# Cross-attention: values written onto their block diagonal by ScalarE and VectorE, scores as two products over 64 rows

**Profile.** The page is one execution under the profiler, slowest core; times in us unless marked ns, Lnnn a source line. Parts: engine busy times, 40 slices in busy tenths (PEclk is TensorE's granted clock), DMA queues, the critical chain, the costliest instruction groups (busy, mean ns, idle before and its releaser), DMA issues. The chain is left out here.

```text
span 1502.2 us, 27612 instructions
## 1 busy us (share of the span) xinstructions
PE 1283.4 (85%) x8876; PEld 1188.4 (79%) x8877; DVE 947.2 (63%) x2057; ACT 710.7 (47%) x1239; POOL 594.7 (40%) x696
## 2 busy tenths in 40 slices
PE   5899999969512999999965999999878999979998
PEld 5889899969412988888855999999867888868877
DVE  4666676758601543333345877777668878788886
ACT  3555555632100334444433666666434444546664
POOL 4122222217574001111125655553034545457776
PEclk9999999985755999999986999999889999989999
DMA  3222222232121022323223334332020000000001
GB/s 87 74 74 74 74 74 74 66 85 57 58 104 70 1 76 85 84 84 84 84 77 57 60 58 65 56 53 40 12 99 1 0 0 0 1 8 29 21 21 35
DMA packets 128538, 81.18 MB, mean 54 GB/s; under 512 B 70474, under 2 KB 120934, under 8 KB 128230
## 3 DMA queue, kind: packets, MB, share of 16 engines
q1 hardware_dynamic: 113968, 60.12, 15.5%
q0 software_dynamic: 11904, 16.82, 5.5%
q10 hardware_dynamic: 2614, 3.57, 0.8%
HBM read 40.94 MB, written 31.53 MB: 48 GB/s over the span
## 5 line engine op out<-in xcount | busy, mean ns | idle before, releaser
L706 PEld LDWEIGHTS PSUM<-s_a_v_diagonal,s_a_prob_t 128*128 128x128 f32 x1280 | 160.4, 195 | 35.5 <-DMA s_a_v_diagonal<-s_a_v 27.4
L706 PE MATMUL PSUM<-s_a_v_diagonal,s_a_prob_t 128*128 128x54 f32 (+2 forms) x1280 | 163.5, 277 | 28.5 <-DMA s_a_v_diagonal<-s_a_v 25.3
L1122 POOL TENSOR_TENSOR s_m_x_hi<-s_m_bias,s_ones 128x128 fp32r<-128x128 f32 x72 | 28.7, 399 | 261.2 <-PE PSUM L1495 185.5
L1640 POOL TENSOR_TENSOR s_f_h_lo<-s_f_h,s_f_h_hi 128x512 fp32r<-128x512 f32 x64 | 86.7, 1363 | 111.9 <-ACT s_f_h_hi L1607 111.8
L582 ACT ACTIVATE s_a_prob_t<-PSUM 128x640 f32<-128x640 f32 x128 | 89.9, 702 | 79.2 <-PE PSUM L692 77.8
L1360 DVE TENSOR_TENSOR s_m_h<-PSUM,s_m_h 128x256 f32<-128x256 f32 x72 | 30.6, 425 | 139.9 <-ACT s_m_h L1166 139.9
L408 DVE TENSOR_REDUCE s_a_row_max<-PSUM 128x8 f32<-128x624 f32 x128 | 102.7, 803 | 25.1 <-PE PSUM L637 21.4
L817 POOL DMA_INDIRECT s_x<-sorted_y,s_slots x60 | 94.2, 1570 | 48.6 <-DMA s_x<-sorted_y,s_slots 33.1
L566 ACT ACTIVATE s_a_prob<-s_a_prob 128x624 f32<-128x624 f32 x128 | 92.4, 724 | 23.6 <-DVE s_a_prob L415 19.3
L415 DVE TENSOR_TENSOR s_a_prob<-PSUM,s_a_row_max 128x624 f32<-128x624 f32 x128 | 100.0, 802 | 2.2
L692 PE MATMUL PSUM<-s_ident,s_a_prob 128*128 128x128 f32 x640 | 92.6, 276 | 2.0 <-ACT s_a_prob L566 2.0
(11 more groups left out here) (295 smaller groups left out, 4384.8 us busy)
## 6 DMA issues: line engine op xcount, KB each, us to landing
s_m_xn<-sorted_x SPq DMA_DIRECT2D x12, 771.0 KB, 5.5
sorted_y<-s_m_xn SPq DMA_DIRECT2D x11, 768.0 KB, 7.0
sorted_x<-s_zeros SPq DMA_DIRECT2D x16, 514.0 KB, 4.2
s_a_kd<-s_a_k_parts SPq DMA_DIRECT2D x256, 19.5 KB
s_x<-x SPq DMA_DIRECT2D x16, 256.0 KB, 3.6
s_moe_raw<-moe_w SPq DMA_DIRECT2D x16, 256.0 KB
y<-s_x SPq DMA_DIRECT2D x16, 256.0 KB, 2.1
s_late_raw<-moe_w SPq DMA_DIRECT2D x11, 256.0 KB, 2.7
```

The costliest lines, as they stand in the source:

```text
L706: last = pe.matmul(a.o_ps[:, first:first + heads, :], a.prob_t[j % 2][:, c, :], a.v_diagonal[b.z][:, j // BT, at:at + heads * VW].rearrang ...
L1640: pool.tensor_tensor(f.h_lo[m % 4][:], f.h[m % 4][:], f.h_hi[m % 4][:].bitcast(F32), ALU.subtract).then_inc(f.h_split, 1)
```

**Timings so far.**

- median of 3 runs: 1501.33 us (1500.12 to 1501.49)
- the profiled execution: 1503.98 us, span 1502.2 us, mean granted clock 0.917
- busy share of the span: TensorE 85%, VectorE 63%, ScalarE 47%, GpSimd 40%
- stage 0 (attention of layer 0): from about 30 to 335 us of the span
- stage 1 (attention of layer 1): from about 805 to 1085 us
- one block in stage 1: 17.26 us (inverse deviation of two blocks, 909.56 and 926.82 us)
- chain that ended last: TensorE 18%, SyncE's queue 14% (L2294 9%, L2288 4%), VectorE 6%
- longest waits of TensorE in the stages: for `v_diagonal` at L706: 25.3 us in 22 waits

**Computes.**

```python
Q = split_heads(layernorm(x) @ Wq + bq)          # 16 heads of 16
K = split_heads(ctx @ Wk + bk)                   # 77 keys
V = split_heads(ctx @ Wv + bv)
scores = einsum('bhnd,bhmd->bhnm', Q, K) / sqrt(16)
scores = where(masked, -inf, scores)
attn = softmax(scores)
out = einsum('bhnm,bhmd->bhnd', attn, V)
x = x + tanh(g) * (merge_heads(out) @ Wp + bp)   # layer 0; layer 1 adds the normalised query instead
```

**Change tried.**

- Keys are laid out as 64 main keys and 16 tail keys (13 real, 3 padding), so a head has 80 columns and eight heads 640. The exponential writes the main part of the heads, two heads to a chunk, into four chunks and the tails of all eight heads into the fifth: two instructions in place of one.
- Values no longer go through `v` and DMAs. The tail keys are repeated in the context, so that the product gives values in all 128 rows; ScalarE copies the main rows onto the diagonal (two instructions), VectorE multiplies the tail rows by a mask of heads onto it (two instructions).
- Keys are one fp32 product in place of three in fp32r.
- The value bias is folded into the output bias once per stage; the output bias leaves the projection and is added by GpSimd to the residual, which in stage 1 also replaces a copy by ScalarE.
- Score products contract over 64 rows (four heads) in place of 128; the two halves go to two PSUM banks and alternate. `kd` holds four heads' columns in place of eight.
- The order of work inside the blocks of VectorE, ScalarE and TensorE is shifted in some places.

```diff
             def spread(a, b):
-                sp.wait_ge(a.kv_done, b.count + 1)
+                sp.wait_ge(a.k_split, b.count + 1)
                 for h in range(HPC):
                     rows = slice(h * HD, (h + 1) * HD)
-                    sp.dma_start(a.kd[b.z][rows, :, :, h, :].bitcast(F32), a.k_parts[b.z][rows].bitcast(F32)).then_inc(a.kd_in[b.z], 16)
-
-                sp.wait_ge(a.x_split, b.count + 1)
-                values = a.v[b.z][:].rearrange("k (m h) n -> k m h n", m=KC)
-                for h, key, keys, c, row in value_pieces():
-                    at = column_of(c) + (h - heads_of(c)[0]) * VW
-                    sp.dma_start(a.v_diagonal[b.z][row:row + keys, :, at:at + VW],
-                                 values[key:key + keys, :, h]).then_inc(a.v_spread[b.z], 16)
+                    sp.dma_start(a.kd[b.z][rows, :, :, h % (HPC // 2), :].bitcast(F32), a.k_parts[b.z][rows].bitcast(F32)).then_inc(a.kd_in[b.z], 16)
...
+            def value_tails(b):            # VectorE
+                after(dve, a.pv_ps, UNITS * (b.count - 1))
+                tails = a.misc[MAIN:P, DIM:2 * DIM].rearrange("p (m h n) -> p m h n", m=KC, n=HD)
+                for half in range(2):
+                    heads = slice(half * HPC // 2, (half + 1) * HPC // 2)
+                    last = dve.tensor_tensor(a.v_diagonal[b.z][half * MAIN:half * MAIN + MAIN, :, 1, heads, 0:HD], tails[:, :, heads, :],
+                                             headmask[MAIN:P, HPC // 2:].unsqueeze(1).unsqueeze(3).broadcast_to([MAIN, KC, HPC // 2, HD]),
+                                             ALU.mult)
+                last.then_inc(a.v_tail, 1)
...
+            def values(b):                 # ScalarE
+                act.wait_ge(a.k_split, b.count + 1)
+                after(act, a.pv_ps, UNITS * (b.count - 1))
...
+                main = a.misc[0:MAIN, DIM:2 * DIM].rearrange("p (m c h n) -> p m c h n", m=KC, h=2, n=HD)
+                for h in range(2):
+                    last = act.activation(a.v_diagonal[b.z][h * MAIN:(h + 1) * MAIN, :, 0, h::2, 0:HD], main[:, :, :, h, :], ACT.Copy)
+                last.then_inc(a.v_main, 1)
...
             def exponential(b, j):
                 act.wait_ge(a.scores_read, UNITS * b.count + j + 1)
-                act.activation(a.prob[j % 2], a.prob[j % 2], ACT.Exp,
+                after(act, a.pt_ps, UNITS * b.count + j - 1)
+                main, tail = a.pairs[j % 2][:, 0:PC - 1, :], a.pairs[j % 2][:, PC - 1, :]
+                act.activation(main.rearrange("p c (h n) -> p (c h) n", h=2), a.prob[j % 2][:, :, 0:MAIN], ACT.Exp, scale=HD ** -0.5)
+                act.activation(tail.rearrange("p (h n) -> p h n", n=TAIL), a.prob[j % 2][:, :, MAIN:], ACT.Exp,
                                scale=HD ** -0.5).then_inc(a.exp_done, 1)
...
             def keys_values(b):            # TensorE
...
                 for m in range(KC):
-                    product(pe, a.misc[:, m * CTXP:(m + 1) * CTXP],
-                            [(a.w_hi[:, WK, k, m * P:(m + 1) * P], a.w_lo[:, WK, k, m * P:(m + 1) * P],
-                              a.ctx_hi[b.z][:, k, :], a.ctx_lo[b.z][:, k, :]) for k in range(KC)])
+                    for k in range(KC):
+                        pe.matmul(a.misc[:, m * CTXP:(m + 1) * CTXP], a.w_raw[:, RAW_K, k * DIM + m * P:k * DIM + (m + 1) * P],
+                                  a.ctx[b.z][:, k, 0:CTXP], start=k == 0, stop=k == KC - 1)
...
             def score(b, j):
...
-                q_hi = a.q_hi[b.z][:, m, qt * P:(qt + 1) * P]
-                q_lo = a.q_lo[b.z][:, m, qt * P:(qt + 1) * P]
-                for c in range(2):
-                    heads = slice(c * HPC // 2, (c + 1) * HPC // 2)
-                    ps = a.scores[:, j % 2, c, 0:HPC // 2 * CTXP].rearrange("p (h n) -> p h n", n=CTXP)
-                    last = product(pe, ps, [(q_hi, q_lo, a.kd_hi[b.z][:, m, heads, :], a.kd_lo[b.z][:, m, heads, :])],
-                                   start=False)
+                queries = (a.q_hi[b.z], a.q_lo[b.z], a.q_hi[b.z])
+                keys = (a.kd_hi[b.z], a.kd_hi[b.z], a.kd_lo[b.z])
+                for i in range(3):
+                    for c in range(2):
+                        rows = slice(c * P // 2, (c + 1) * P // 2)
+                        ps = a.scores[:, j % 2, c, 0:HPC // 2 * CTXP].rearrange("p (h n) -> p h n", n=CTXP)
+                        last = pe.matmul(ps, queries[i][rows, m, qt * P:(qt + 1) * P], keys[i][rows, m],
+                                         start=False, stop=i == 2, skip_group_check=True)
...
             def weigh_values(b, j):
...
-                if j == 0:
-                    pe.wait_ge(a.v_spread[b.z], 16 * PIECES * (b.half + a.base // 2 + 1))
-                for c in range(PC):
-                    first, heads = heads_of(c)
-                    at = column_of(c)
-                    last = pe.matmul(a.o_ps[:, first:first + heads, :], a.prob_t[j % 2][:, c, :],
-                                     a.v_diagonal[b.z][:, j // BT, at:at + heads * VW].rearrange("p (h n) -> p h n", n=VW),
-                                     start=c == 0, stop=c == PC - 1, skip_group_check=True)
+                v = a.v_diagonal[b.z]
+                pe.matmul(a.o_ps[:], a.prob_t[j % 2][:, PC - 1, :], v[:, j // BT, 1], start=True, stop=False, skip_group_check=True)
+                for c in range(PC - 1):
+                    last = pe.matmul(a.o_ps[:, 2 * c:2 * c + 2, :], a.prob_t[j % 2][:, c, :], v[:, j // BT, 0, 2 * c:2 * c + 2],
+                                     start=False, stop=c == PC - 2, skip_group_check=True)
                 last.then_inc(a.pv_ps, 1)
...
             def project(b, ahead):
...
-                    product(pe, ps, [(a.o_hi[:, k, t * P:(t + 1) * P], a.o_lo[:, k, t * P:(t + 1) * P],
-                                      a.w_hi[:, WP, k, :], a.w_lo[:, WP, k, :]) for k in range(KC)], stop=False)
-                    last = pe.matmul(ps, ones_r[:], a.bias_parts[:], start=False, stop=True)
+                    last = product(pe, ps, [(a.o_hi[:, k, t * P:(t + 1) * P], a.o_lo[:, k, t * P:(t + 1) * P],
+                                             a.w_hi[:, WP, k, :], a.w_lo[:, WP, k, :]) for k in range(KC)])
...
+            def add_bias(b):               # GpSimd
+                pool.wait_ge(a.ln_done, b.count + 1)
...
+                bias = a.bias[:].unsqueeze(1).broadcast_to([P, BT, DIM])
+                if a.stage == 0:
+                    pool.tensor_tensor(tiles(b), tiles(b), bias, ALU.add).then_inc(a.ln_kept, 1)
+                else:
+                    pool.tensor_tensor(z_kept[:, bass.ds(BT * b.n, BT), :], a.xn[:], bias, ALU.add).then_inc(a.ln_kept, 1)
```

The order in the block bodies, cut to what moves (VectorE, ScalarE, TensorE):

```diff
                 score_max(b, 0)
+                less_max(b, 0)
                 score_max(b, 1)
-                less_max(b, 0)
+                if behind:
+                    normalise(b.last(), 2)
                 less_max(b, 1)
...
                 exponential(b, 0)
+                if ahead:
+                    keys_rounded(b.next())
                 exponential(b, 1)
-                if ahead:
-                    keys_rounded(b.next())
                 transposed(b, 0)
+                if ahead:
+                    values(b.next())
                 mask_laid(b, 2)
...
                 score(b, 0)
+                if behind:
+                    weigh_values(b.last(), 2)
                 score(b, 1)
                 if behind:
                     transpose_prob(b.last(), 3)
-                    weigh_values(b.last(), 2)
                 if ahead:
                     keys_values(b.next())
                 transpose_prob(b, 0)
                 if behind:
                     weigh_values(b.last(), 3)
+                transpose_prob(b, 1)
                 if ahead:
                     transpose_x(b.next())
-                transpose_prob(b, 1)
                 weigh_values(b, 0)
```

More of the change, by code:

```diff
@@ L18 @@
 CTX = 77
-CTXP = CTX + 1
+MAIN, TAIL = 64, 16
+CTXP = MAIN + TAIL
 HEADS, HD = 16, 16
@@ L28 @@
 PAIRS = HPC * CTXP
-PC = -(-PAIRS // P)
+PC = PAIRS // P
 MT = 4
@@ L63 @@
 COL_T2 = COL_G2 + HC
[L64 to L90, removed]
+COL_BV = COL_T2 + HC
+COLS = COL_BV + 2 * KC
+MAIN_COLS = HPC * VW
 def after(engine, semaphore, value):
@@ L230, in flamingo_kernel @@
             mask_done = sem("a_mask_done")
+            cleared = sem("a_cleared")
             v_ones = sem("a_v_ones")
-            v_spread = [sem(f"a_v_spread{z}") for z in range(2)]
+            v_main = sem("a_v_main")
+            v_tail = sem("a_v_tail")
             ctx_round = sem("a_ctx_round")
@@ new lines, in __init__, with context_part @@
+                self.row_sum = [sb(scope, n + f"row_sum{z}", [P, HPC, 1]) for z in two]
+                sb(scope, n + "gap", [P, 8])
+                def context_part(part, z):
+                    return sb(scope, n + f"ctx_{part}{z}", [P, KC, P], F32R)
+                second = [context_part(part, 1) for part in ("hi", "lo")]
```

(92 more changed lines are left out.)

138 lines of the change are left out of this document (70 added, 68 removed).

**Predicted.** SyncE's issues were taken to bound stage 0 and TensorE stage 1, then TensorE both. Blocks of 15.2 us save 3.1 and 2.1 us over 15 blocks each, 78 us, plus a few from memsets: 1420 us, range 1385 to 1463.

**Effect.** The edit saved 4.1% of the run time.

| | before | after |
|---|---|---|
| median | 1501.41 us (1500.12 to 1502.13) | 1437.72 us (1437.47 to 1447.46) |
| ratio | | 0.9593, 95% interval 0.9552 to 0.9633 |
| span of the profiled execution | 1502.2 us | 1435.7 us |

The change makes the kernel 64 us faster. Three lines of the page of the kernel after: the span, TensorE's and the other engines' busy time, and the chain that ended last.

A forecast was written before the change was run, and what follows sets the result against it.

The forecast's parts named there:

- The first attention is bound by the issues of SyncE's queue, with TensorE close behind.: Kernel before, stage 0: a block costs 18.3 us, value issues 10.35 and key issues 5.16, with TensorE busy 92%.
- The second attention is bound by TensorE.: Kernel before, stage 1: a block takes 17.3 us, with TensorE busy 97% and VectorE 76% at full clock.
- Halves of the scores run side by side and save 1.7 us a block.: TensorE's score products, both attentions: overlapping 64-row products halve the 3.4 us a block, saving 1.7 us.
- Four key products in fp32 cost 0.98 us instead of 1.34.: TensorE's key products, each block: four in fp32 replace twelve, priced from value products, saving 0.36 us.
- A block takes 15.2 us, 14.5 of work and 0.7 of waits.: Both attentions after the change: TensorE's work falls from 16.8 to 14.5 us, and some 0.7 us of waits come on top.
- the sum: TensorE's work per block: 16.8 us less 0.36 for keys, 0.22 for biases and 1.7 for scores, giving 14.5 us.
- halves that do not overlap: Alternative case for the 64-row score products in both attentions: about 16.7 us a block and a time near 1463 us.
- VectorE and ScalarE grow by 0.2 and 1.5 us a block and stay off the path.: Both attentions: VectorE's 12.6 to 13.1 us grows by about 0.2, ScalarE's 10.3 to 11.2 by about 1.5.
- A few microseconds from smaller memsets.: Before the second attention: smaller memsets save a few us beyond the 78 us from the blocks.
- The total of 1420 us: Whole kernel: predicted time 1420 us, range 1385 to 1463; faster 0.94, same 0.02, slower 0.04.

**Why the prediction held in its total and missed in two steps.**

The main cause is the load on SyncE's queue. In the kernel before, twelve issues of value pieces a block, 10.35 us, together with 5.2 us of key issues and the small loads made a block 18.4 us long in the first attention and 17.1 us in the second (290.2 and 270.6 us over about 15.8 blocks). With nothing but those value issues left out after the second block, the kernel took 1463.30 us, 38.9 us less than the 1502.20 us of the kernel before in the same series: 61% of the 63.7 us that the whole change gave. The rest follows from two more runs, each of which adds a part (median; stage lengths and the rest in us from the profiled execution):

| kernel | median | first attention | second attention | rest |
|---|---|---|---|---|
| before | 1501.41 us | 290.2 | 270.6 | 941.4 |
| value issues left out | 1463.30 us | 261.1 | 258.7 | 940.8 |
| the change, with scores over 128 rows | 1453.35 us | 254.4 | 261.5 | 935.2 |
| the whole change | 1437.72 us | 250.1 | 256.3 | 929.3 |

So the queue gave 38 to 39 us; keys in fp32, the biases and the new order of work 10 us net of the work that ScalarE and VectorE took over, which were not told apart; the score products over 64 rows, with the key diagonal of half the size that comes with them, 16 us. These are differences of medians from three series of runs, in which the kernel before took 1501.41, 1501.85 and 1502.20 us, so each is good to a microsecond or two. They also hold in this order alone: put into the kernel before by themselves, the products over 64 rows gave nothing, and they gave 12 us once the value issues were out.

Point by point:

- **The first attention is bound by the issues of SyncE's queue, with TensorE close behind.** Right. Leaving the issues out took the block from 18.4 to 16.4 us, with TensorE busy 99%. Loading the queue again in the kernel after, with twelve issues that nobody waits for, made the block 21.2 us, the time of the queue's issues and the steps between them. So the issuing alone sets the pace, with no one waiting for the data to arrive.
- **The second attention is bound by TensorE.** Wrong; this is the first step that failed. TensorE was busy 97% of its time at the full clock, but the queue was full as well: keys at 901.36 us, values at 906.44, context at 916.98, weights at 917.54, keys again at 918.12. The trace of the kernel before could have told: from 900 to 960 us 93% of the chain of work that ended last lies on SyncE's queue. The score products over 64 rows, put into the kernel before alone, took work from TensorE and gave nothing (ratio 1.0012, 0.9999 to 1.0024), and leaving out the issues took 11.9 us off this stage. TensorE's own work, 16.4 us a block, stood within 5% of the queue's 17.1, so its busy share could not tell the two apart. The forecast for this stage was little hurt by it, as the change emptied the queue too.
- **Halves of the scores run side by side and save 1.7 us a block.** They do run side by side; the saving was mis-sized, and this is the second step that failed. Two products start together, and the groups of the kernel after say the same: 512 products of 358 ns on average would be 183 us in a row, and they cover 90.2 us.

```profile
L708 PE MATMUL PSUM<-s_a_kd,s_a_q_hi 64*128 64x320 f32 x512 | 90.2, 358 | 1.9 <-ACT PSUM L598 1.1 <-DVE s_a_q_lo L370 0.9
...
L708 PE MATMUL PSUM<-s_a_kd,s_a_q_lo 64*128 64x320 f32 x256 | 39.9, 308 | 0.0
```

With the scores put back over 128 rows the two attentions were 4.3 and 5.2 us longer, 0.3 us a block over 31 blocks, not 1.7. Three pairs in place of six products save 0.44 us of a unit, but in the unit looked at the way from 128 rows into the pairs cost 0.09 us more, the first pair 0.10, the last pair up to the next product 0.08 and the fp32 product behind it 0.11; each of the four units of a block goes into the narrow shape and out again. From the last product before the scores to the second one behind, this unit took 1.19 us against 1.25 us, and the four units of a block in the first attention saved 0.06, 0.18, 0.00 and 0.06 us. The Trainium skill, page "TensorEngine Tiling (Array Packing)", section "Key Properties", says that tiles work independently, in parallel, and that a change of the tiling mode drains the engine. The trace agrees with the first, as two products start within 0.01 us of each other, and fits the second, with 0.15 us for a pair once running and 0.25 us for the first one; a drain as such is not seen in it. The other 6 us that the halves brought (935.2 − 929.3) lie outside the attentions, and 4.9 of them are seen where a key diagonal of half the size is cleared. Ahead of the second attention VectorE's two clearings take 2.46 us in place of 4.86. Ahead of the first GpSimd's end at 13.15 us in place of 15.70, and VectorE's two normalising instructions beside them take 1.25 us in place of 3.73; that the clearing holds them up is read from the times alone.
- **Four key products in fp32 cost 0.98 us instead of 1.34.** Right in direction, too small: they take 0.81 us, 0.53 less. The price had been taken from value products, which measured 0.24 us each; a key product takes 0.20.
- **A block takes 15.2 us, 14.5 of work and 0.7 of waits.** It takes 15.9. TensorE's busy time is 15.5 us a block (78.04 of 80 us), 1.0 above the sum: the halves save 1.4 less, while the keys save 0.17 more and the sum had started 0.4 too high, from 16.8 us of work a block where 16.4 was measured with the value issues left out. Its gaps are 0.4 us. With the scores over 128 rows a block took 16.2 us from keys to keys and the kernel 1453.35 us, where the prediction had 16.7 and 1463 for halves that do not overlap.
- **VectorE and ScalarE grow by 0.2 and 1.5 us a block and stay off the path.** They stayed nearly off it, with TensorE busy 97.5% of the time, but both sizes missed. In the first attention VectorE grew by 0.7 us a block, from 12.6 to 13.3 (66.89 of 80 us now), ScalarE by 0.8, from 10.3 to 11.1.
- **A few microseconds from smaller memsets.** 12.1 us came from outside the two attentions, 5.9 of them with the key diagonal of half the size; the other 6 were not looked into.

The total of 1420 us was 18 us too low. In the profiled executions the first attention gave 40.1 us where the sum had 46.5, and the second 14.3 where it had 31.5; the parts outside gave 9 us more than the 3 us allowed for them. That leaves 15 us; the other 3 us are between those spans, which fell by 66.5 us, and the medians, which fell by 63.7. That the total missed by no more is in part luck: the halves alone were put 1.4 us a block too high, 43 us over 31 blocks, and what took more than half of that back, less of TensorE's other work than the sum had and more from outside the attentions, had not been foreseen.

**What to carry to other kernels.**

Add up the issue times of a DMA queue for one round of a loop and hold the sum against the round. A queue whose issues follow one another without a gap can be the bound even where a compute engine is busy 97% of the time, as in the second attention here; work taken from the compute engine then turns into waits. Read the chain of that very stretch, and not only the busy shares, before naming the bound.

Two narrow products that share the array saved half their time here only while they ran: count the changes of shape around them before pricing the saving. Whether more products of one shape in a row would have saved more was not tried.

Twelve small copies inside SBUF took 10.35 us of the issuing queue in every block, while the DMA engines were busy 30% to 39% of the time. Two masked multiplies by VectorE and two copies by ScalarE, engines with room, replaced them.

**What the runs showed of the hardware that was not expected.**

- Products over different halves of the rows overlap even when the program has three of one half ahead of three of the other: both first products start at 196.87 to 196.88 us, and the time of the one run was 1436.58 us, where the halves in turn took 1437.72.
- A DMA of 52 x 2 pieces of 72 bytes from SBUF to a DRAM area held SyncE's queue for 1.06 us (12.71 us for twelve), one of the value pieces from SBUF to SBUF for 0.86 us (10.35 us for twelve).
- A change of TensorE between products over 128 rows and pairs over 64 took back most of what the pairs saved: 0.38 of 0.44 us in one unit.
